# Weight preparation of a four-layer graph network split into parts between the first group's stages, with the first tokens and the adjacency at the head of the load queue

## The chip, the cores and the metric

One core of a Trainium2 chip runs the whole program. The metric is device microseconds from start to end of one execution, and the time of a kernel is the median of its runs. Before the change that is 1675.54 us, the median of three runs (1674.49 to 1675.89).

## The reference

The input x has 128 graphs of 64 nodes with 256 features, and all graphs share one adjacency matrix adj (64 x 64). Four layers follow one another, each as x = layernorm(x + layer(x)). Cut to what matters here:

```
# layer 0: three steps of a gated update, h = x at first
a = adj @ h;  av = concat(a, a)
z = sigmoid(av @ w3.T + b3 + h @ u3.T + bu3)
r = sigmoid(av @ w4.T + b4 + h @ u3.T + bu3)
hv = tanh(av @ w5.T + b5 + (r*h) @ u5.T + bu5)
h = (1-z)*h + z*hv
# layer 1: rel = adj.T * (x Wq.T)(x Wk.T).T, rows divided by their norm; rel @ (x Wv.T)
# layer 2: attention of 8 heads masked by adj (w_qkv, w_proj), then o + layernorm(o)
# layer 3: graph attention: h = x W, logits from a and leaky relu, softmax, elu(att @ h + beta*h)
```

All is in 32-bit floats.

## The kernel before, in words

**Tiling.** Two graphs fill 128 partitions, and four such pairs (512 tokens) make a group; there are 16 groups. A group passes through three streams: A is layer 0, B is layer 1 and the start of layer 2, C is the rest. The list `ORDER` at the head of the file, written out by hand, says in which order the stages of the streams come in one turn of the loop. A fourth number in an entry, "late", puts the stage one turn later. Each engine (TensorE, ScalarE, VectorE, GpSimd) walks through the same list and issues its own part of each stage (`run`, `whole_program`); semaphores tie them together. Four turns ahead of the loop and three behind it are written out straight, the loop does the rest. In the first turn only stream A of group 0 has work: turn_x and then steps 0 and 1 of layer 0. Step 2 of group 0 falls into the second turn, beside turn_x of group 1.

**A step of layer 0.** `neighbours` multiplies tokens (x_in at step 0, h_tok later) by adjT_bd, the adjacency of two graphs on a diagonal (L504). The result is rounded to ah by ScalarE (L782), and VectorE forms the rest al (L985). h is split into hh (L777) and hl (L977) in the same way. Each product of the gates is then three products of the split parts (`parts3`, L466): gate_u, gate_r, gate_z and gate_w are 12 such matmuls each. `gate_v` adds the product of u5 with r*h in full precision (L546, eight matmuls). ScalarE takes tanh (L793, L799, L805), VectorE updates h (L1002, L1005, L1008), `turn_h` transposes it (L555), and ScalarE copies it to h_tok (L818) for the next step. Accumulators of layer 0 are in psA; B uses psB and C uses psC.

**Preparation.** Ahead of the first group every engine does its part of the weight preparation. VectorE folds the two halves of w4, w3 and w5 (L937), as av holds the same matrix twice. TensorE turns u3, w4, w3, w5, u5, Wv and W (`turn_weight`, L417, four transposes each), multiplies Wq by Wk (L437, eight matmuls) and W by a (L448). ScalarE rounds each result to its high half (L740 to L760), VectorE subtracts to get the low half (L941 to L951, L968) and makes the mask, the diagonal of beta and sums of biases (L953 to L966). Then TensorE waits for p_done_act, p_done_dve and p_done_pool before its first stage. The raw weights lie in buffers that later stages use: w3, w4, w5, u3, u5 in probs and probsT, Wq, Wk, Wv and W in tr and tz, w_qkv and w_proj in y1 to y3.

**Queues.** SyncE issues all large loads in order (L278 to L295): adj to adj2 twice, u3, w4, w3, w5, u5, Wv, Wq, Wk, W, w_proj, w_qkv twice, then adj twice to adj_bd, which TensorE's first transpose needs (L423), and only then x of group 0. x of the next group waits until GpSimd has copied the block and TensorE has used it. GpSimd issues the small loads (biases, a, rows), fills several buffers and then takes part in the stages.

```
            pe.wait_ge(p_load["adjbd"].s, 32)
            nc.tensor.transpose(psA[:, 0, 0:P], adj_bd[:, :], ident[:, :]).then_inc(p_turned.s, 1)
...
            pe.wait_ge(p_done_act.s, 1)
            pe.wait_ge(p_done_dve.s, 1)
            pe.wait_ge(p_done_pool.s, 1)
```

Of the kernel before, what the change touches and what calls it, by code (L numbers as in the profile page):

```python
# [22 lines left out]
ALU = mybir.AluOpType  # L23
# [3 lines left out]
P = 128  # L27
# [3 lines left out]
MASKED = -3.0e38  # L31
# [35 lines left out]
def gnn_kernel(nc, x, adj, w3, w3_b, u3, u3_b, w4, w4_b, w5, w5_b, u5, u5_b, Wq, Wk, Wv,  # L67
# [5 lines left out]
    H = D // P  # L73
# [8 lines left out]
    with ExitStack() as ctx:  # L82
# [3 lines left out]
        def sig(name, per=0):  # L86
# [81 lines left out]
        Wq_in, Wk_in, Wv_in, W_in = (  # L168
            b[:, k, :].rearrange("p (c i) -> p c i", c=H) for b in (tr, tz) for k in range(2))
# [18 lines left out]
        p_small = sig("p_small")  # L188
# [88 lines left out]
        def _(sp):  # L277
            sp.dma_start(adj2[0:N, :], adj).then_inc(p_load["adj2"].s, 16)  # L278
            sp.dma_start(adj2[N:P, :], adj).then_inc(p_load["adj2"].s, 16)
            for dst, src, n in ((u3_in, u3, "u3"), (w4_in, w4, "w4"), (w3_in, w3, "w3"), (w5_in, w5, "w5"),  # L280
                                (u5_in, u5, "u5"), (Wv_in, Wv, "wv"), (Wq_in, Wq, "wq"), (Wk_in, Wk, "wk"),
                                (W_in, W, "W"), (wp_in, w_proj, "wp")):
                sp.dma_start(dst, src.rearrange("(c p) i -> p c i", p=P)).then_inc(p_load[n].s, 16)
            for c in range(H):
                sp.dma_start(qkv_in[c], w_qkv[c * P:(c + 1) * P, :]).then_inc(p_load["qkv"].s, 16)
# [23 lines left out]
            for g in range(3):  # L309
                run_ahead(g, None)  # L310
# [102 lines left out]
        def _(pe):  # L413
# [9 lines left out]
            nc.tensor.transpose(psA[:, 0, 0:P], adj_bd[:, :], ident[:, :]).then_inc(p_turned.s, 1)  # L423
            pe.wait_ge(p_load["u3"].s, 16)
            turn_weight(psA[:, 1, :], u3_in)
            for k, (bank, src) in enumerate(((psC[:, 0, :], w4_in), (psC[:, 1, :], w3_in), (psB[:, 0, :], w5_in))):
                pe.wait_ge(p_fold.s, k + 1)
                turn_weight(bank, src)
            pe.wait_ge(p_load["u5"].s, 16)
            turn_weight(psB[:, 1, :], u5_in)  # L430
            pe.wait_ge(p_load["wv"].s, 16)
            turn_weight(psB[:, 2, :], Wv_in)
            pe.wait_ge(p_load["wq"].s, 16)
            pe.wait_ge(p_load["wk"].s, 16)
            for i in range(H):
                for c in range(H):
                    last = nc.tensor.matmul(psB[:, 3, i * D:(i + 1) * D], Wq_in[:, c, i * P:(i + 1) * P],  # L437
                                            Wk_in[:, c, :], start=(c == 0), stop=(c == H - 1))
            last.then_inc(p_turned.s, 1)
# [757 lines left out]
```

## Time and profile before

| | |
|---|---|
| median of three runs | 1675.54 us |
| the profiled execution | 1676.58 us |
| span of its instructions | 1674.8 us |
| mean granted TensorE clock | 0.968 |
| TensorE, VectorE, ScalarE, GpSimd busy | 92%, 65%, 52%, 17% |

The profiled execution is one of its own, 1.04 us above the median. The span goes from its first to its last instruction, and 1.8 us lie around it. In rows of the trace PE is TensorE's matmuls, PEld its weight loads, DVE is VectorE, ACT is ScalarE, POOL is GpSimd and SPq is SyncE's issuing. L504 is line 504 of the kernel. What stands in square brackets is the engine's idle time before the instruction and what ended it. "Granted clock" 1.00 is 2.4 GHz and 0.50 is 1.2 GHz.

### The profile page before, as it was taken

The page shows a single profiled execution, that of the slowest core. Times are in us where ns is not written, and L with a number is a line of the kernel's source. Part 1 is how long each engine was busy: PE and PEld are TensorE (multiplying, and loading weights), DVE is VectorE, ACT ScalarE, POOL GpSimd, SP SyncE. Part 2 cuts the span into 40 slices and gives each one's busy share as a digit, 9 for nine tenths or more (in the row PEclk, how much of TensorE's full clock was granted, in tenths as well). Part 3 has the DMA queues.
Part 4 walks back from the last instruction along what each step waited for, and adds up shares of the span by engine and source line. Part 5 has one row for each costly group of instructions (what it writes and reads, how often), then busy time and mean ns, then how long its engine had stood idle before and what let it go on. Part 6 is the DMA issues. An engine that isn't in the chain of part 4 may idle for free.

```text
span 1674.8 us, 28735 instructions
## 1 busy us (share of the span) xinstructions
PE 1536.9 (92%) x11149; PEld 1253.8 (75%) x11149; DVE 1082.0 (65%) x2438; ACT 871.6 (52%) x1568; POOL 278.0 (17%) x293
## 2 busy tenths in 40 slices
PE   3889899999999999999999999999999999999763
PEld 3667687877878787778878787787878778787652
DVE  2444765857577685857668585857758575875743
ACT  2344454555555555555555555555645555565432
POOL 4001020212112021211202021210202121120311
PEclk9989999999999999999999999999999999999785
DMA  3000000000000000000000000000000000000000
GB/s 124 13 13 0 14 1 1 26 2 26 1 0 25 0 25 0 25 0 0 25 0 25 0 25 0 11 14 0 25 0 25 0 25 0 0 13 1 14 14 13
DMA packets 20888, 22.00 MB, mean 13 GB/s; under 512 B 1552, under 2 KB 19728, under 8 KB 20848
## 3 DMA queue, kind: packets, MB, share of 16 engines
q1 hardware_dynamic: 20224, 21.04, 3.9%
q8 instruction: 28, 0.46, 0.1%
q0 software_dynamic: 624, 0.40, 0.1%
q14 instruction: 12, 0.10, 0.0%
HBM read 13.05 MB, written 8.39 MB: 13 GB/s over the span
## 4 chain that ended last, share of the span: by engine, by line
PE 71%; DVE 16%; ACT 7%; issue 3%; DMA 1%; POOL 1%; SPq 1%; DVEq 0%; ACTq 0%; POOLq 0%
PE psA L466 32%; PE psB L466 6%; PE psB L481 5%; PE psA L546 5%; PE psA L504 4%; PE psC L481 3%; DVE th L1005 3%; DVE h L1008 3%; DVE th L1002 3%; PE psB L607 3%; ACT vbd L879 2%; PE psB L565 2%; PE psC L720 2%; PE psB L618 2%; PE psC L466 2%
## 5 line engine op out<-in xcount | busy, mean ns | idle before, releaser
L1002 DVE TENSOR_TENSOR th<-th,h 128x512 f32<-128x512 f32 x96 | 66.0, 688 | 212.3 <-ACT th L805 212.3
L546 PE MATMUL psA<-tr,u5t 128*128 128x512 f32 x384 | 172.5, 592 | 0.0
L406 POOL TENSOR_TENSOR pre<-pre,y 128x512 f32<-128x512 f32 x32 | 41.8, 1325 | 683.5 <-DVE pre L1161 683.5
L805 ACT ACTIVATE th<-psA,bias_h 128x512 f32<-128x512 f32 x96 | 66.0, 688 | 151.3 <-PE psA L546 150.9
L546 PEld LDWEIGHTS psA<-tr,u5t 128*128 128x128 f32 x384 | 71.6, 189 | 71.7 <-issue 69.0
L787 ACT COPY tz<-psA 128x512 f32<-128x512 f32 x96 | 56.0, 584 | 95.4 <-PE psA L466 95.4
L504 PE MATMUL psA<-adjT_bd,h_tok 128*128 128x128 f32 x512 | 74.3, 306 | 26.8 <-ACT h_tok L818 26.8
L990 DVE SCALAR_TENSOR_TENSOR tr<-tr,h 128x512 f32<-128x512 f32 x96 | 65.1, 689 | 51.4 <-ACT tr L793 50.6
L777 ACT CAST hh<-h 128x512 fp32r<-128x512 f32 x96 | 58.2, 624 | 77.1 <-DVE h L1008 77.1
L466 PE MATMUL psA<-hh,u3h 128*128 128x512 f32 x192 | 82.1, 428 | 12.3 <-DVE al L985 11.5
L793 ACT ACTIVATE tr<-psA,bias_r 128x512 f32<-128x512 f32 x96 | 65.8, 686 | 52.3 <-PE psA L466 51.6
L799 ACT ACTIVATE tz<-tz,bias_z 128x512 f32<-128x512 f32 x96 | 69.0, 720 | 43.9 <-DVE tz L996 42.5
L504 PEld LDWEIGHTS psA<-adjT_bd,h_tok 128*128 128x128 f32 x512 | 68.3, 215 | 29.5 <-ACT h_tok L818 29.5
L823 ACT ACTIVATE y<-pre,ln_nbC,ln_rsC 128x256 f32<-128x256 f32 x128 | 66.6, 593 | 44.2 <-POOL ln_nbC L373 44.2
L369 POOL TENSOR_TENSOR ln_rsC<-ln_veC,minus_half 128x4 f32<-128x4 f32 x48 | 48.7, 1014 | 233.9 <-DVE ln_nmC L1038 233.9
L996 DVE TENSOR_TENSOR tz<-psA,tz 128x512 f32<-128x512 f32 x96 | 66.1, 688 | 30.3 <-PE psA L466 30.3
L985 DVE TENSOR_TENSOR al<-psA,ah 128x512 fp32r<-128x512 f32 x96 | 63.4, 684 | 33.6 <-ACT ah L782 33.4
L1053 DVE TENSOR_TENSOR yTl<-psB,yTh 128x512 fp32r<-128x512 f32 x64 | 41.3, 685 | 61.8 <-ACT yTh L842 61.8
L977 DVE TENSOR_TENSOR hl<-h,hh 128x512 fp32r<-128x512 f32 x96 | 74.6, 790 | 9.6 <-ACT hh L777 7.0
L782 ACT CAST ah<-psA 128x512 fp32r<-128x512 f32 x96 | 56.4, 587 | 45.5 <-PE psA L504 42.7
L466 PE MATMUL psA<-ah,w5h 128*128 128x512 f32 x192 | 78.1, 407 | 0.0
L466 PE MATMUL psA<-ah,w3h 128*128 128x512 f32 x192 | 77.5, 403 | 0.0
(241 smaller groups left out, 4584.2 us busy)
## 6 DMA issues: line engine op xcount, KB each, us to landing
x_in<-in_x_dram SPq DMA_DIRECT2D x16, 512.0 KB, 4.1
out_dram<-y SPq DMA_DIRECT2D x16, 512.0 KB, 3.1
probs<-in_L_gnn_w_w_dram SPq DMA_DIRECT2D x2, 512.0 KB, 5.4
y<-in_L_gnn_w_qkv_dram SPq DMA_DIRECT2D x2, 384.0 KB, 11.1
probsT<-in_L_gnn_u_w_dram SPq DMA_DIRECT2D x2, 256.0 KB, 6.1
probsT<-in_L_gnn_w_w_dram SPq DMA_DIRECT2D x1, 512.0 KB, 7.2
tz<-in_L_gnn_Wv_dram SPq DMA_DIRECT2D x1, 256.0 KB, 9.0
tr<-in_L_gnn_Wq_dram SPq DMA_DIRECT2D x1, 256.0 KB, 9.0
```

Source lines behind the costliest of these rows:

```text
L466: last = nc.tensor.matmul(out, w_[:, c, cols], x_[:, c, :], start=start and n == 0, stop=stop and n == 3 * H - 1, skip_group_check=reopened)
L481: last = nc.tensor.matmul(out, x_[:, c, rows], w_[:, c, cols], start=n == 0, stop=n == 3 * H - 1)
L504: last = nc.tensor.matmul(psA[:, f, t * P:(t + 1) * P], src[:, t, f * P:(f + 1) * P], adjT_bd[:, :], start=True, stop=True)
L546: last = nc.tensor.matmul(dst, u5t[:, c, cols], rh[:, c, :], start=False, stop=(c == H - 1))
L793: nc.scalar.activation(tr[:, f, :], psA[:, f, :], ACT.Tanh, bias=bias_r[:, f:f + 1], scale=0.5).then_inc(tr_ready.s, 1)
L799: nc.scalar.activation(tz[:, f, :], tz[:, f, :], ACT.Tanh, bias=bias_z[:, f:f + 1], scale=0.5).then_inc(tz_ready.s, 1)
L805: nc.scalar.activation(th[:, f, :], psA[:, f, :], ACT.Tanh, bias=bias_h[:, f:f + 1]).then_inc(th_ready.s, 1)
L823: nc.scalar.activation(dst[:, t, :], src[:, t, :], ACT.Identity, bias=ln_nb[s][:, t:t + 1], scale=ln_rs[s][:, t:t + 1]).then_inc(ln_out[s] ...
L977: TT(hl[:, f, :], h[:, f, :], f32(hh[:, f, :]), ALU.subtract).then_inc(hl_ready.s, 1)
L990: nc.vector.scalar_tensor_tensor(out=rh[:, f, :], in0=tr[:, f, :], scalar=1.0, in1=h[:, f, :], op0=ALU.add, op1=ALU.mult).then_inc(rh_read ...
L996: TT(tz[:, f, :], psA[:, f, :], tz[:, f, :], ALU.add).then_inc(zsum_ready.s, 1)
L1002: TT(th[:, f, :], th[:, f, :], h[:, f, :], ALU.subtract).then_inc(d_ready.s, 1)
```

## The change

The preparation no longer stands in one block. It becomes five pseudo-stages of a stream "P" in ORDER, which run for group 0 alone: prep_gates after neighbours of step 0 (weights of layer 0), prep_b after gate_v of step 0 (Wv, Wq x Wk, W), prep_b_low after turn_h of step 0, prep_c after gate_z of step 1 (w_qkv, w_proj, W's halves, mask), and prep_done after turn_h of step 1. The gates of step 0 get waits of their own on the halves of their weights. SyncE issues x of group 0 first, then adj_bd, then the weights in the old order, and adj2 last. Wq, Wk, Wv and W are loaded to pre2 and pre, as tr and tz are in use by then; their preparation results, and the turned adjacency, go to other banks of psB and psC. Of VectorE's part the old lines are left out below; the same operations stand in the new functions, the biases' sums in prep_gates.

```diff
--- before.py
+++ after.py
...
+    ("B", "attend", 0, 1), ("B", "divide", 0, 1), ("A", "turn_x", 0, 0), ("A", "neighbours", 0, 0), ("P", "prep_gates", 0, 0),
...
+    ("A", "gate_v", 0, 0), ("P", "prep_b", 0, 0), ("A", "update", 0, 0), ("B", "products_t", 0, 0), ("C", "residual2", 0, 0),
...
+    ("A", "turn_h", 0, 0), ("P", "prep_b_low", 0, 0), ("B", "products_v", 0, 0), ("B", "relate", 0, 0), ("C", "stats", 1, 0),
...
+    ("B", "normalise_y", 0, 0), ("A", "gate_z", 1, 0), ("P", "prep_c", 0, 0), ("C", "products_s", 0, 0), ("B", "turn_y", 1, 0),
...
+    ("A", "turn_h", 1, 0), ("P", "prep_done", 0, 0),
...
-        Wq_in, Wk_in, Wv_in, W_in = (
-            b[:, k, :].rearrange("p (c i) -> p c i", c=H) for b in (tr, tz) for k in range(2))
+        Wq_in, Wk_in, Wv_in, W_in = (b[:, 2 * k:2 * k + 2, :] for b in (pre2, pre) for k in range(2))
...
-                g = i + {"A": 3, "B": 2, "C": 1}[stream] - late
+                g = i + {"P": 3, "A": 3, "B": 2, "C": 1}[stream] - late
+                if stream == "P" and not first(g):
+                    continue
...
-            sp.dma_start(adj2[0:N, :], adj).then_inc(p_load["adj2"].s, 16)
-            sp.dma_start(adj2[N:P, :], adj).then_inc(p_load["adj2"].s, 16)
...
+            turn_x(0, 0)
+            sp.wait_ge(p_adj0.s, 1)
+            for b in range(2):
+                sp.dma_start(adj_bd[b * N:(b + 1) * N, b * N:(b + 1) * N], adj).then_inc(p_load["adjbd"].s, 16)
...
-            sp.wait_ge(p_adj0.s, 1)
-            for b in range(2):
-                sp.dma_start(adj_bd[b * N:(b + 1) * N, b * N:(b + 1) * N], adj).then_inc(p_load["adjbd"].s, 16)
...
-            for g in range(3):
+            sp.dma_start(adj2[0:N, :], adj).then_inc(p_load["adj2"].s, 16)
+            sp.dma_start(adj2[N:P, :], adj).then_inc(p_load["adj2"].s, 16)
+            for g in range(1, 3):
...
+            nc.tensor.transpose(psB[:, 3, 0:P], adj_bd[:, :], ident[:, :]).then_inc(p_turned.s, 1)
+
+            def prep_gates(g, n):
+                pe.wait_ge(p_load["u3"].s, 16)
+                turn_weight(psB[:, 2, :], u3_in)
+                for k, (bank, src) in enumerate(((psC[:, 0, :], w4_in), (psC[:, 1, :], w3_in), (psB[:, 0, :], w5_in))):
+                    pe.wait_ge(p_fold.s, k + 1)
+                    turn_weight(bank, src)
+                pe.wait_ge(p_load["u5"].s, 16)
+                turn_weight(psB[:, 1, :], u5_in)
+
+            def prep_b(g, n):
+                pe.wait_ge(p_hi.s, 3)
+                pe.wait_ge(p_lo.s, 2)
+                pe.wait_ge(p_load["wv"].s, 16)
+                turn_weight(psB[:, 2, :], Wv_in)
+                pe.wait_ge(p_load["wq"].s, 16)
+                pe.wait_ge(p_load["wk"].s, 16)
+                for i in range(H):
+                    for c in range(H):
+                        last = nc.tensor.matmul(psB[:, 3, i * D:(i + 1) * D], Wq_in[:, c, i * P:(i + 1) * P],
+                                                Wk_in[:, c, :], start=(c == 0), stop=(c == H - 1))
+                last.then_inc(p_turned.s, 1)
+                pe.wait_ge(p_load["W"].s, 16)
+                turn_weight(psC[:, 0, :], W_in)
+
+            def prep_b_low(g, n):
+                pe.wait_ge(p_hi.s, 9)
+                pe.wait_ge(p_lo.s, 3)
+                pe.wait_ge(p_load["a"].s, 32 * H)
+                for i in range(H):
+                    for c in range(H):
+                        last = nc.tensor.matmul(psC[:, 1, 2 * i:2 * i + 2], WT[:, c, i * P:(i + 1) * P],
+                                                a_sb[:, :, c], start=(c == 0), stop=(c == H - 1))
+                last.then_inc(p_wa.s, 1)
+
+            def prep_done(g, n):
+                pe.wait_ge(p_done_act.s, 1)
+                pe.wait_ge(p_done_dve.s, 1)
+                pe.wait_ge(p_done_pool.s, 1)
+
+            def gate_weights(g, step, hi, lo):
+                if first(g) and step == 0:
+                    pe.wait_ge(p_hi.s, hi)
+                    pe.wait_ge(p_lo.s, lo)
...
+                elif first(g):
+                    pe.wait_ge(p_hi.s, 1)
...
+                gate_weights(g, step, 2, 1)
+                gate_weights(g, step, 3, 2)
+                gate_weights(g, step, 4, 3)
+                gate_weights(g, step, 5, 4)
+                gate_weights(g, step, 6, 4)
...
+            nc.scalar.copy(adjT_bd[:, :], psB[:, 3, 0:P]).then_inc(p_hi.s, 1)
+
+            def prep_gates(g, n):
+                for k, (dst, bank) in enumerate(((u3h, psB[:, 2, :]), (w4h, psC[:, 0, :]), (w3h, psC[:, 1, :]),
+                                                 (w5h, psB[:, 0, :]))):
+                    act.wait_ge(p_turned.s, k + 2)
+                    nc.scalar.copy(whole(dst), bank).then_inc(p_hi.s, 1)
+                act.wait_ge(p_turned.s, 6)
+                nc.scalar.mul(whole(u5t), psB[:, 1, :], 0.5).then_inc(p_hi.s, 1)
+
+            def prep_b(g, n):
+                for k, (dst, bank) in enumerate(((wvh, psB[:, 2, :]), (mh, psB[:, 3, :]))):
+                    act.wait_ge(p_turned.s, k + 7)
+                    nc.scalar.copy(whole(dst), bank).then_inc(p_hi.s, 1)
+                act.wait_ge(p_turned.s, 9)
+                nc.scalar.copy(WT.rearrange("p c o -> p (c o)"), psC[:, 0, :]).then_inc(p_hi.s, 1)
+
+            def prep_c(g, n):
+                act.wait_ge(p_load["qkv"].s, 32)
+                for c in range(H):
+                    nc.scalar.copy(qkvh[:, c, :], qkv_in[c]).then_inc(p_hi.s, 1)
+                act.wait_ge(p_load["wp"].s, 16)
+                nc.scalar.copy(wph[:, :, :], wp_in).then_inc(p_hi.s, 1)
+                nc.scalar.copy(w3gh[:, :, :], W_in).then_inc(p_hi.s, 1)
+                act.wait_ge(p_wa.s, 1)
+                nc.scalar.copy(wa32[:, :, :].rearrange("p c w -> p (c w)"), psC[:, 1, 0:2 * H]).then_inc(p_wa_sb.s, 1)
+                act.wait_ge(p_wa_sb.s, 1)
+                act.wait_ge(p_was0.s, 2)
+                nc.scalar.copy(first32(was_h), wa32[:, :, :]).then_inc(p_hi.s, 1)
+
+            def prep_done(g, n):
+                act.wait_ge(p_hi.s, 14)
+                act.sem_inc(p_done_act.s, 1)
+                act.wait_ge(p_done_dve.s, 1)
...
+                if first(g) and step == 0:
+                    act.wait_ge(p_sums.s, 5)
...
+            def fold(w_, n):
                 dve.wait_ge(p_load[n].s, 16)
                 TT(w_[:, :, 0:D], w_[:, :, 0:D], w_[:, :, D:2 * D], ALU.add).then_inc(p_fold.s, 1)
...
+
+            def low(hi, lo, src, k):
+                dve.wait_ge(p_hi.s, k)
+                TT(lo, src, f32(hi), ALU.subtract).then_inc(p_lo.s, 1)
+
+            def prep_gates(g, n):
+                fold(w4_in, "w4")
+                fold(w3_in, "w3")
+                fold(w5_in, "w5")
+                low(whole(u3h), whole(u3l), psB[:, 2, :], 2)
+                dve.wait_ge(p_load["bias"].s, 80 * H)
+                TT(bias_z[:, :], biases[:, 0, :], biases[:, 3, :], ALU.add).then_inc(p_sums.s, 1)
+                TT(bias_r[:, :], biases[:, 1, :], biases[:, 3, :], ALU.add).then_inc(p_sums.s, 1)
+                TT(bias_h[:, :], biases[:, 2, :], biases[:, 4, :], ALU.add).then_inc(p_sums.s, 1)
+                low(whole(w4h), whole(w4l), psC[:, 0, :], 3)
+                dve.wait_ge(p_sums.s, 3)
+                nc.vector.tensor_scalar(bias_z[:, :], bias_z[:, :], 0.5, None, ALU.mult).then_inc(p_sums.s, 1)
+                nc.vector.tensor_scalar(bias_r[:, :], bias_r[:, :], 0.5, None, ALU.mult).then_inc(p_sums.s, 1)
+                low(whole(w3h), whole(w3l), psC[:, 1, :], 4)
+                low(whole(w5h), whole(w5l), psB[:, 0, :], 5)
+
+            def prep_b_low(g, n):
+                low(whole(wvh), whole(wvl), psB[:, 2, :], 7)
+                low(whole(mh), whole(ml), psB[:, 3, :], 8)
+
+            def prep_c(g, n):
+                dve.wait_ge(p_load["adj2"].s, 32)
+                nc.vector.tensor_scalar(mask_add[:, :], adj2[:, :], 0.0, MASKED, ALU.is_equal, ALU.mult).then_inc(p_small.s, 1)
+                dve.wait_ge(p_load["beta"].s, 16)
+                dve.wait_ge(p_ident.s, 1)
+                for b in range(2):
+                    rows = slice(b * N, (b + 1) * N)
+                    nc.vector.tensor_scalar(beta_eye[rows, :], ident[rows, rows], beta_col[rows, 0:1], None, ALU.mult
+                                            ).then_inc(p_small.s, 1)
+                for c in range(H):
+                    low(qkvh[:, c, :], qkvl[:, c, :], qkv_in[c], 10 + c)
+                low(wph[:, :, :], wpl[:, :, :], wp_in, 12)
+                low(w3gh[:, :, :], w3gl[:, :, :], W_in, 13)
+                low(first32(was_h), first32(was_l), wa32[:, :, :], 14)
+
+            def prep_done(g, n):
+                dve.wait_ge(p_load["rows"].s, 48)
+                dve.wait_ge(p_lo.s, 11)
+                dve.wait_ge(p_small.s, 3)
+                dve.sem_inc(p_done_dve.s, 1)
+                dve.wait_ge(p_done_act.s, 1)
...
```

## Rows read from the trace of the kernel before

**Rows 1.** The page: span, and TensorE's busy time, share and instructions.

```profile
span 1674.8 us, 28735 instructions
...
PE 1536.9 (92%) x11149; PEld 1253.8 (75%) x11149; DVE 1082.0 (65%) x2438; ACT 871.6 (52%) x1568; POOL 278.0 (17%) x293
```

**Rows 2.** The chain that ended last: start us, us, what.

```profile
10.98 11.44 DMA adj_bd<-in_adj_dram
```

**Rows 3.** SyncE's queue, timeline: start us, us of issuing, what.

```profile
0.74 0.56 SPq L278 DMA_DIRECT2D adj<-in_adj_dram  x1
...
4.15 0.54 SPq L283 DMA_DIRECT2D probsT<-in_L_gnn_u_w_dram  x1
...
11.83 30.31 SPq L295 DMA_DIRECT2D x_in<-in_x_dram  x2
```

**Rows 4.** DMA issues, KB, us to landing: stretches 40:60, 2.55:3.05, 4.1:4.7, 6.5:7.1.

```profile
x_in<-in_x_dram SPq DMA_DIRECT2D x1, 512.0 KB, 3.4
...
probs<-in_L_gnn_w_w_dram SPq DMA_DIRECT2D x1, 512.0 KB, 4.6
...
probsT<-in_L_gnn_u_w_dram SPq DMA_DIRECT2D x1, 256.0 KB, 8.8
...
biases<-in_L_gnn_u_b_dram POOLq DMA_DIRECT2D x2, 0.5 KB, 5.2
```

**Rows 5.** Timeline, group 0, step 0: start us, us, engine, line, what.

```profile
36.12 1.94 PE L492 MATMUL psA<-ident,x_in 128*128 128x128 f32 x8 [4.10 <-ACTq L763]
...
41.36 0.58 PE L466 MATMUL psA<-hh,u3h 128*128 128x512 f32 x1
...
41.78 0.39 PE L466 MATMUL psA<-hh,u3l 128*128 128x512 f32 x1
...
42.32 0.69 DVE L985 TENSOR_TENSOR al<-psA,ah 128x512 fp32r<-128x512 f32 x1 [1.01 <-ACT ah L782]
...
44.58 0.39 PE L466 MATMUL psA<-ah,w4h 128*128 128x512 f32 x1
...
52.82 3.59 PE L546 MATMUL psA<-tr,u5t 128*128 128x512 f32 x8
```

**Rows 6.** Timeline, weight preparation.

```profile
23.65 1.92 PE L417 MATMUL psC<-ident,probs 128*128 128x128 f32 x8
...
27.91 1.90 PE L437 MATMUL psB<-tr 128*128 128x256 f32 x8
...
29.65 0.60 PE L417 MATMUL psA<-ident,tz 128*128 128x128 f32 x4
...
30.80 1.58 ACT L751 CAST qkvh<-y 128x768 fp32r<-128x768 f32 x2
...
33.51 0.20 ACT L760 CAST was_h<-wa 128x4 fp32r<-128x4 f32 x1
...
34.03 0.69 DVE L951 TENSOR_TENSOR w3gl<-tz,w3gh 128x512 fp32r<-128x512 f32 x1
```

**Rows 7.** Timeline, between step 0 and step 1.

```profile
56.45 0.69 ACT L805 ACTIVATE th<-psA,bias_h 128x512 f32<-128x512 f32 x1 [1.03 <-PE psA L546]
...
59.10 0.69 DVE L1008 SCALAR_TENSOR_TENSOR h<-th,h 128x512 f32<-128x512 f32 x1
...
60.35 1.06 ACT L818 COPY h_tok<-psA 128x512 f32<-128x512 f32 x2
```

**Rows 8.** Timeline, end of step 1.

```profile
74.18 0.72 ACT L799 ACTIVATE tz<-tz,bias_z 128x512 f32<-128x512 f32 x1 [0.65 <-DVE tz L996]
...
77.92 0.69 ACT L805 ACTIVATE th<-psA,bias_h 128x512 f32<-128x512 f32 x1 [3.02 <-PE psA L546]
...
78.64 0.69 DVE L1002 TENSOR_TENSOR th<-th,h 128x512 f32<-128x512 f32 x1 [4.49 <-ACT th L805]
```

**Rows 9.** Windows: busy us by engine (count), PEclk, DMA share, GB/s.

```profile
36.10:41.40 5.30, 5.28 (x25) 5.08 (x25) 1.98 (x3) 2.79 (x5) 0.00 (x0) 0.50 0.00 0
...
62.00:62.50 0.50, 0.50 (x5) 0.50 (x4) 0.00 (x0) 0.00 (x0) 0.00 (x0) 0.54 0.00 0
```

More of the change, by code:

```diff
@@ L187, in gnn_kernel @@
         p_wa_sb = sig("p_wa_sb")
-        p_small = sig("p_small")
+        p_small, p_sums = sig("p_small"), sig("p_sums")
         p_done_act, p_done_dve, p_done_pool = sig("p_done_act"), sig("p_done_dve"), sig("p_done_pool")
@@ L422, in _ @@
             pe.wait_ge(p_load["adjbd"].s, 32)
[L423 to L439, printed above, removed]
-            pe.wait_ge(p_load["W"].s, 16)
@@ L441, in _ @@
-            pe.wait_ge(p_hi.s, 1)
-            turn_weight(psA[:, 0, :], W_in)
-            pe.wait_ge(p_hi.s, 9)
-            pe.wait_ge(p_load["a"].s, 32 * H)
-            pe.wait_ge(p_lo.s, 1)
-            for i in range(H):
-                for c in range(H):
-                    last = nc.tensor.matmul(psA[:, 1, 2 * i:2 * i + 2], WT[:, c, i * P:(i + 1) * P],
-                                            a_sb[:, :, c], start=(c == 0), stop=(c == H - 1))
-            last.then_inc(p_wa.s, 1)
@@ L724, in _ @@
             whole_program(pe, dict(
+                prep_gates=prep_gates, prep_b=prep_b, prep_b_low=prep_b_low, prep_done=prep_done,
                 turn_x=turn_x, neighbours=neighbours, gate_u=gate_u, gate_r=gate_r, gate_z=gate_z, gate_w=gate_w, gate_v=gate_v, turn_h=turn_h,
@@ L735, in _ @@
             act.wait_ge(p_turned.s, 1)
-            nc.scalar.copy(adjT_bd[:, :], psA[:, 0, 0:P]).then_inc(p_hi.s, 1)
-            for k, (dst, bank) in enumerate(((u3h, psA[:, 1, :]), (w4h, psC[:, 0, :]), (w3h, psC[:, 1, :]),
-                                             (w5h, psB[:, 0, :]))):
-                act.wait_ge(p_turned.s, k + 2)
-                nc.scalar.copy(whole(dst), bank).then_inc(p_hi.s, 1)
-            act.wait_ge(p_turned.s, 6)
-            nc.scalar.mul(whole(u5t), psB[:, 1, :], 0.5).then_inc(p_hi.s, 1)
@@ L744, in _ @@
-            for k, (dst, bank) in enumerate(((wvh, psB[:, 2, :]), (mh, psB[:, 3, :]))):
-                act.wait_ge(p_turned.s, k + 7)
-                nc.scalar.copy(whole(dst), bank).then_inc(p_hi.s, 1)
-            act.wait_ge(p_turned.s, 9)
-            nc.scalar.copy(WT.rearrange("p c o -> p (c o)"), psA[:, 0, :]).then_inc(p_hi.s, 1)
-            act.wait_ge(p_load["qkv"].s, 32)
-            for c in range(H):
-                nc.scalar.copy(qkvh[:, c, :], qkv_in[c]).then_inc(p_hi.s, 1)
-            act.wait_ge(p_load["wp"].s, 16)
@@ L922, in _ @@
             whole_program(act, dict(
+                prep_gates=prep_gates, prep_b=prep_b, prep_c=prep_c, prep_done=prep_done,
                 turn_x=turn_x, neighbours=neighbours, gate_u=gate_u, gate_r=gate_r, gate_z=gate_z, gate_v=gate_v, update=update,
@@ L950, in _ @@
-            dve.wait_ge(p_hi.s, 13)
-            TT(w3gl[:, :, :], W_in, f32(w3gh[:, :, :]), ALU.subtract).then_inc(p_lo.s, 1)
-            dve.wait_ge(p_load["adj2"].s, 32)
-            nc.vector.tensor_scalar(mask_add[:, :], adj2[:, :], 0.0, MASKED, ALU.is_equal, ALU.mult).then_inc(p_small.s, 1)
-            dve.wait_ge(p_load["beta"].s, 16)
-            dve.wait_ge(p_ident.s, 1)
-            for b in range(2):
-                rows = slice(b * N, (b + 1) * N)
-                nc.vector.tensor_scalar(beta_eye[rows, :], ident[rows, rows], beta_col[rows, 0:1], None, ALU.mult
-                                        ).then_inc(p_small.s, 1)
@@ L967, in _ @@
-            dve.wait_ge(p_hi.s, 14)
-            TT(first32(was_l), wa32[:, :, :], f32(first32(was_h)), ALU.subtract).then_inc(p_lo.s, 1)
-            dve.wait_ge(p_load["rows"].s, 48)
-            dve.wait_ge(p_lo.s, 11)
-            dve.wait_ge(p_small.s, 8)
-            dve.sem_inc(p_done_dve.s, 1)
+            def low(hi, lo, src, k):
[16 more added lines that the diff above has]
+                low(whole(w5h), whole(w5l), psB[:, 0, :], 5)
@@ new lines, in prep_b_low @@
+            def prep_b_low(g, n):
[10 more added lines that the diff above has]
+                                            ).then_inc(p_small.s, 1)
+                for c in range(H):
+                    low(qkvh[:, c, :], qkvl[:, c, :], qkv_in[c], 10 + c)
+                low(wph[:, :, :], wpl[:, :, :], wp_in, 12)
+                low(w3gh[:, :, :], w3gl[:, :, :], W_in, 13)
+                low(first32(was_h), first32(was_l), wa32[:, :, :], 14)
@@ L1163, in _ @@
             whole_program(dve, dict(
+                prep_gates=prep_gates, prep_b_low=prep_b_low, prep_c=prep_c, prep_done=prep_done,
                 turn_x=turn_x, neighbours=neighbours, gate_r=gate_r, gate_z=gate_z, update=update, turn_h=turn_h,
```

45 lines of the change are left out of this document (5 added, 40 removed), and 5 rows, old and new, of the table ORDER.

## The prediction

> **What bounds the kernel now.** I read the page first. The span is 1674.8 us and TensorE is busy for 92% of it [rows 1]. That busy share says where the middle of the program is limited, but the change touches nothing in the loop, so the question is only how early the loop's chain starts, and whether what is put into it makes it longer.
>
> The chain of waits answers the first half. Its early part has one large piece that no engine works in: 11.44 us of the load of adj_bd, ending at 22.42, and the first transposes of tokens start only at 36.12, after TensorE has been idle for 4.1 us [rows 2, 5]. The reader is to see two delays in a row: about 22.5 us of loads, then 13.6 us in which all weights are turned, rounded and split, while nothing of group 0 runs. The issues on SyncE's queue tell why the first is so long: the queue starts at 0.74 and the block of first tokens goes out at 11.83 (the row joins it with the second block, issued some 30 us later), behind everything else [rows 3]. The adjacency is needed by TensorE's very first transpose, and it stands just ahead of those tokens, so the first work waits for over four megabytes of weights.
>
> The timeline of the first group shows the second half. After its start at 36.12 the group is a chain of stages that need one another: tokens turned, neighbours, 48 gate products, eight of u5, tanh, update, turn. The gate products begin at 41.36 and u5's at 52.82 [rows 5]. No other group runs beside it, so ScalarE and VectorE have holes: ScalarE is free from the end of its second tz tanh at 74.90 to 77.92 [rows 8].
>
> **The change, part by part.** I call X the start of the first token transpose: 36.12 now.
>
> *Loads.* x goes first, then the adjacency, then the weights in the old order. The 512 KB block lands 3.4 us after its issue when the queues are quiet, and the first 512 KB weight needed 4.6 us while the queues were starting [rows 4]. From an issue at 0.74 that gives 4.1 to 5.3. I take the later, since it too is a transfer in the first microseconds; the two adjacency pieces, 32 KB together, follow at its heels. Add 0.3 us for the adjacency's transpose: X = 5.6. Bounds: 4.4, and 7.0 if it fares like a load with others ahead of it. The fit in "DMA: Bandwidth & Descriptors", Anatomy of one DMA, of the Trainium skill, about 2 us plus bytes over 436 GB/s (made for loads issued by GpSimd), would land x at an estimated 3.9, which would make the sum 1.4 us smaller; no load in this case's first microseconds was that quick.
>
> *Up to the gates.* From X to the end of the neighbours' products is 5.24 us (36.12 to 41.36), and VectorE is through with its second al at 42.32 + 0.69, that is X + 6.9 [rows 5]. Both stay. Then comes prep_gates. Its folds stand behind al on VectorE: three by 0.69 [rows 6] (the row of w3gl, the same shape, also with two inputs in SBUF), so the last ends at X + 9.0. They don't wait for loads: w5 and u5 are the fourth and fifth weights; u5 was issued at 4.15 and landed 8.8 us later, at 13.0 [rows 3, 4]. Between w4, issued after 2.55 and landed near 7.2, and u5 lie 1.25 MB in 5.8 us, so x's 512 KB ahead of it cost 2.3 us at most; that would be 15.3, against the X + 9.6 = 15.2 at which it is wanted. But x moves while the queues would still be empty, so I take 14 and no wait. The u biases landed 5.2 us after issues that end by 7.2, at 12.4 [rows 4]; they are wanted at 15. TensorE turns w5 after its fold and then u5, four transposes each: 0.60 us at the faster rate, 0.96 at the slower (eight in 1.92) [rows 6]. By then TensorE has been at work almost without a stop for six microseconds, as it had from 22.6 to the faster rows; I take 0.60. So the gates begin at X + 9.05 + 1.2 = X + 10.25, that is 15.85, against 41.36. The low halves of w4, w3 and w5 come on VectorE within three more 0.69 us, ahead of the stages that need them (each gate stage takes 2.75 us).
>
> *The gates of step 0.* Now the 48 products take 11.46 us, as the first pair is slow (0.42 apart) and a wait for al stands between. From 44.58 to 52.82 there are 36 steps, 0.229 each [rows 5]. In the changed kernel al is long there, so 48 by 0.229 = 11.0. The products of u5 begin at 26.85 instead of 52.82: **26.0 us earlier**.
>
> *prep_b* comes after gate_v. TensorE turns wv (0.60), multiplies Wq by Wk (eight in 1.90) and turns W (0.60): 3.1 us in a hole, as the update of h is done only at 59.79, 2.7 us after the second th tanh at 57.14 [rows 6, 7]. ScalarE pays more: its casts of wv, m (the product) and W must wait for these products, and the last, near 0.6 us, ends around 60.0 in today's times. Only then come hh twice and the h_tok copies, which now start at 60.35 [rows 7]; they would start at about 61.1. **+0.8.** Bounds: nothing, and +2 if the three casts fall one after another behind the last product. prep_b_low puts two 0.69 us subtractions on VectorE and eight small products on TensorE behind the update; they lie under the h_tok copies and the neighbours' products. If that cover is gone they cost 1.4.
>
> *The clock.* TensorE's granted clock falls to 0.50 at 62.0, after the sparse stretch of the update (0.54 is the mean of the half microsecond in which it fell) [rows 9], and neighbours and first gates run slow until it rises. prep_b fills that stretch. I count **-0.4**, between -0.9 and nothing.
>
> *prep_c* follows gate_z of step 1. On ScalarE it is what now stands from 30.80 to 33.71, 2.9 us [rows 6], and the hole is 74.90 to 77.92, 3.0 us [rows 8]: it fits. VectorE's subtractions trail the casts: w3gl ended 3.92 after the first cast began (34.72 against 30.80), then was_l. From 74.90 that gives about 79.0, where the first update starts at 78.64 now [rows 8]. **+0.4.** Bounds: 0 and 2.
>
> *prep_done* is a handshake after turn_h of step 1, where all three engines pass within a microsecond and wait for h_tok anyway: **+0.1**, at most 0.5.
>
> *Sum:* -26.0 + 0.8 - 0.4 + 0.4 + 0.1 = **-25.1**. After it every stage has its old neighbours in its old order, and the chain to the end moves as a block. The second block of tokens waits for POOL's copy, and POOL still has its fills to do first; it isn't wanted until step 2 is under way. The profiled execution took 1676.58 us (span 1674.8) and would take 1651.5. The median of the three runs, 1675.54, is 1.0 lower: 1650.4.
>
> **The rivals.**
> A. *The lower clock stays through preparation and first gates.* TensorE is idle for about 1.4 us between u3's transposes and w4's, because the fold waits for al. Today it stood idle in front of group 0, and from 36.1 to 41.4 it was granted 0.50, though busy [rows 9]; the full rate is back about 5.5 us after X. If the same held from the first gate product on, w5 and u5 would cost 0.7 more and 5.5 us of products, 13 of them, would go at 0.42 instead of 0.229: 2.5 and 0.7, +3.2. Time 1653.6. Against it: today's idle stretch ahead of X, 4.1 us [rows 5], is more than twice that gap. This is the rule of "TensorE: Matmul & The Clock Gate", HAM oscillation, in the Trainium skill: idle gaps send the array back to its slow state and the next batch starts cold; the drops in rows 9 behave so.
> B. *The parts don't fit the holes.* All bounds at their far ends: prep_b 2, prep_b_low 1.4, prep_c 2, handshake 0.5, no gain from the clock. That is 5.9 against my 0.9: 1655.5. For it: casts and subtractions sit on in-order engines ahead of th and hh, which the path needs.
> C. *Slower than before.* If the sparse first group never held TensorE at the upper level, every gate product of steps 0 to 2 would go at 0.42: 144 by 0.19 = 27.5, and u5's four that lie on the path (3.59 us for eight now) by 0.45 more each, 1.8 per step, 5.4. With 25.1 gained: 1650.4 + 32.9 = 1683. It decides from about 130 slow products on, and speaks against itself: the gates of step 0 ran at the upper level today, with nothing else beside them.
> D. *No gain.* Something later in the program that doesn't depend on the start sets the end, and the 25 us return as a wait there: 1675. The only outside events are loads and stores, and a token block lands in 3.4 us.
> E. *More gain*: x lands near 4.1 and the inserted parts cost nothing: 1648.
>
> **How the numbers follow.** My forecast, 1648.5 to 1653.5, gets 0.72; A 0.11; B 0.10; C 0.02; D 0.02; E 0.03. The predicted time is the first case's. The bounds of X alone give -1.2 and +1.4. Range: 1647 to 1656, which holds E, the forecast, A and most of B. A measurement of this kernel can tell 0.2% (3.4 us) from no change. Faster by more: the forecast, A, B and E, 0.96. Same: D, 0.02. Slower: C, 0.02.
>
> **What would show it.** Right: adj_bd's transpose near 5.3; x's transposes from 5.6; folds from 12.5; gate products from 15.9, 0.229 apart from the first; u5's products at 26.9; h_tok copies of step 0 about 25 us ahead of today's; th tanh of step 1 not held by ScalarE; the first neighbours of step 2 25 us earlier; the rest of the trace the same, shifted. Wrong: x landing after 7; PEclk at 0.50 between 15 and 25; ScalarE still casting when v_ready comes; a stage whose length after 110 us differs from today's by more than 1 us.

## The result, and the profile after

The changed kernel takes 1648.84 us (median of four runs, 1647.18 to 1650.75). The kernel before takes 1675.01 in the runs beside it. The ratio is 0.9846, with a 95% interval of 0.9829 to 0.9863, so some 26 us are gone, 1.5% of the time. The profiled execution took 1650.75, with a span of 1648.9.

The page of the changed kernel, the lines that answer to [rows 1]:

```profile
span 1648.9 us, 28744 instructions
...
PE 1532.7 (93%) x11149; PEld 1249.8 (76%) x11149; DVE 1081.0 (66%) x2438; ACT 871.8 (53%) x1568; POOL 278.3 (17%) x293
```

TensorE's instruction count is the same; the work is only packed tighter. The chain that ended last, early part (start us, us, what), against [rows 2]:

```profile
1.84 4.60 DMA adj_bd<-in_adj_dram
...
7.03 1.71 PE psA L507 x8
...
33.92 0.49 ACT v L774
34.41 1.04 ACT hh L806 x2
```

The load wait at its head is 4.60 us, where it was 11.44. The issues (KB, us to landing), in stretches 0.7 to 1.2, 2.3 to 3.0, 3.05 to 3.5 and 4.6 to 5.2:

```profile
x_in<-in_x_dram SPq DMA_DIRECT2D x1, 512.0 KB, 3.4
...
adj_bd<-in_adj_dram SPq DMA_DIRECT2D x1, 16.0 KB, 4.6
...
probs<-in_L_gnn_w_w_dram SPq DMA_DIRECT2D x1, 512.0 KB, 6.0
...
probsT<-in_L_gnn_u_w_dram SPq DMA_DIRECT2D x1, 256.0 KB, 8.3
```

x is there at 4.1. The second piece of the adjacency, 16 KB issued at 1.84, takes 4.6 us and lands at 6.45. The timeline of group 0, step 0:

```profile
6.58 0.45 PE L424 MATMUL psB<-ident,adj_bd 128*128 128x128 f32 x1 [6.58 <-DMA adj_bd<-in_adj_dram]
6.82 1.91 PE L507 MATMUL psA<-ident,x_in 128*128 128x128 f32 x8
...
8.65 3.75 PE L521 MATMUL psA<-adjT_bd,x_in 128*128 128x128 f32 x16
...
12.20 0.65 PE L418 MATMUL psB<-ident,probsT 128*128 128x128 f32 x4
...
13.67 1.28 DVE L968 TENSOR_TENSOR probs<-probs 128x512 f32<-128x512 f32 x2
...
14.40 1.26 PE L418 MATMUL psC<-ident,probs 128*128 128x128 f32 x8 [1.55 <-DVE probs L968]
...
16.45 0.48 PE L481 MATMUL psA<-hh,u3h 128*128 128x512 f32 x1
...
27.54 3.59 PE L568 MATMUL psA<-tr,u5t 128*128 128x512 f32 x8
```

Against [rows 5]: tokens are turned at 6.82 (36.12), the gates start at 16.45 (41.36), u5's products at 27.54 (52.82). Note the 1.55 us in brackets: TensorE waits for a fold whose weights have long landed, because al stands before it on VectorE. The two places where parts were put on ScalarE and VectorE:

```profile
31.17 0.69 ACT L836 ACTIVATE th<-psA,bias_h 128x512 f32<-128x512 f32 x1 [1.03 <-PE psA L568]
...
34.30 1.15 ACT L806 CAST hh<-h 128x512 fp32r<-128x512 f32 x2
...
35.34 1.08 ACT L849 COPY h_tok<-psA 128x512 f32<-128x512 f32 x2
...
51.63 0.20 ACT L787 CAST was_h<-wa 128x4 fp32r<-128x4 f32 x1
...
52.06 0.69 ACT L836 ACTIVATE th<-psA,bias_h 128x512 f32<-128x512 f32 x1 [0.23 <-PE psA L568]
...
52.75 0.16 DVE L972 TENSOR_TENSOR was_l<-wa,was_h 128x4 fp32r<-128x4 f32 x1
52.83 0.68 DVE L1044 TENSOR_TENSOR th<-th,h 128x512 f32<-128x512 f32 x1
```

ScalarE was free for 3.02 us in front of this tanh before [rows 8]; of that hole prep_c leaves 0.23 us. Last, the granted clock, in windows from the h_tok copies of step 0 to the first gates of step 1: the changed kernel, then the kernel before.

```profile
35.34:39.03 3.69, 2.73 (x23) 2.45 (x22) 2.80 (x5) 2.13 (x5) 0.00 (x0) 1.00 0.00 0
```

```profile
60.35:64.44 4.09, 3.13 (x18) 2.97 (x17) 1.43 (x3) 1.65 (x4) 0.00 (x0) 0.71 0.00 0
```

The first number behind the window is its length, and the third from the end the granted clock. The stretch is 0.4 us shorter at 1.00 than at a mean of 0.71.

**Where the time went**, by landmarks of the two timelines (us, changed against before):

| landmark | before | changed | difference |
|---|---|---|---|
| first token transpose (X) | 36.12 | 6.82 | -29.30 |
| first gate product | 41.36 | 16.45 | -24.91 |
| first u5 product, step 0 | 52.82 | 27.54 | -25.28 |
| h_tok copy, step 0 | 60.35 | 35.34 | -25.01 |
| first u5 product, step 1 | 76.00 | 50.14 | -25.86 |
| first neighbours' product, step 2 | 84.89 | 59.16 | -25.73 |
| token transposes of group 1 | 109.17 | 83.43 | -25.74 |
| end of the span | 1674.8 | 1648.9 | -25.9 |

Nearly all of it is there at the first gate product, and from group 1's token transposes on the program takes as long as before (1565.5 us, 1565.6 before).

### The profile page after: what moved, and what is told of

Read it like the earlier page. It is cut to its first block, busy times and chain, and to the rows that moved or that the text cites. A ratio compares the mean times of both kernels' runs of the same rounds, so it can differ in the third digit from the quotient of the medians.

```text
span 1648.9 us, 28744 instructions
## 1 busy us (share of the span) xinstructions
PE 1532.7 (93%) x11149; PEld 1249.8 (76%) x11149; DVE 1081.0 (66%) x2438; ACT 871.8 (53%) x1568; POOL 278.3 (17%) x293
## 4 chain that ended last, share of the span: by engine, by line
PE 72%; DVE 17%; ACT 7%; issue 3%; POOL 1%; DMA 0%; DVEq 0%; ACTq 0%; SPq 0%; POOLq 0%
PE psA L481 32%; PE psB L481 6%; PE psB L496 5%; PE psA L568 5%; PE psA L521 4%; PE psC L496 3%; DVE th L1047 3%; DVE h L1050 3%; DVE th L1044 3%; PE psB L629 3%; ACT vbd L910 2%; PE psB L587 2%; PE psC L742 2%; PE psB L640 2%; PE psC L481 2%
```

## The experiments

All edits are against the changed kernel, save the first. Landmarks are from each kernel's timeline, in us from the start of its span. X is again the start of the first token transpose, "the gates" the start of the first gate product, and "the next group" is group 1.

**e1, the load order alone** (edit against the kernel before; the lines that take the same loads out of their old places are left out):

```diff
+            sp.dma_start(x_in[:, :, :], x_g[bass.ds(0, 1)].rearrange("a p t d -> (a p) t d")
+                         ).then_inc(x_loaded.s, 16)
+            sp.wait_ge(p_adj0.s, 1)
+            for b in range(2):
+                sp.dma_start(adj_bd[b * N:(b + 1) * N, b * N:(b + 1) * N], adj).then_inc(p_load["adjbd"].s, 16)
...
+            sp.dma_start(adj2[0:N, :], adj).then_inc(p_load["adj2"].s, 16)
+            sp.dma_start(adj2[N:P, :], adj).then_inc(p_load["adj2"].s, 16)
...
-            for g in range(3):
+            for g in range(1, 3):
```

> The load order of the change with the preparation left in one block. My theory: the two halves of the change need each other. The block then waits for its last loads (w_qkv, near 22.2 us) instead of the adjacency, and from the first cast of w_qkv to the first token transpose it takes 5.3 us as before (30.80 to 36.12). So the tokens are turned near 27.5 instead of 36.12: 8.5 us gained, near 1666.5 us. Rival: the halves add up, and the earlier adjacency alone gives the 16 us by which its transpose moves (22.55 to 6.58): near 1659.

Measured: 1669.13 against 1673.44, ratio 0.9968 (0.9953 to 0.9983), so 4.3 us gained where I expected 8.5. The adjacency is turned at 6.71, but X is 28.89, 7.2 us earlier than before and not 16. The theory stands against the rival: from the first cast of w_qkv (23.58) to X it takes 5.31 us as before. But the block's limit is another load than I named. Timeline of e1, TensorE:

```profile
18.97 3.61 PE L439 MATMUL psB<-tr 128*128 128x256 f32 x8 [3.16 <-DMA tr<-in_L_gnn_Wk_dram]
...
28.89 1.94 PE L494 MATMUL psA<-ident,x_in 128*128 128x128 f32 x8 [4.09 <-ACTq L765]
```

It is Wk, not w_qkv. The eight products take 3.61 us where they took 1.90 [rows 6]: TensorE waited 3.16 us for Wk, and the granted clock over these products was 0.53. Group 0 loses 1.4 more on its way to the next group's transposes (103.32 against 109.17, 5.85 gained), and between the h_tok copies and step 1's first u5 product it takes 1.5 longer than before.

**e2, the split alone.** The loads stand in the old order, adj_bd and x last:

```diff
-            turn_x(0, 0)
-            sp.wait_ge(p_adj0.s, 1)
-            for b in range(2):
-                sp.dma_start(adj_bd[b * N:(b + 1) * N, b * N:(b + 1) * N], adj).then_inc(p_load["adjbd"].s, 16)
+            sp.dma_start(adj2[0:N, :], adj).then_inc(p_load["adj2"].s, 16)
+            sp.dma_start(adj2[N:P, :], adj).then_inc(p_load["adj2"].s, 16)
...
+            sp.wait_ge(p_adj0.s, 1)
+            for b in range(2):
+                sp.dma_start(adj_bd[b * N:(b + 1) * N, b * N:(b + 1) * N], adj).then_inc(p_load["adjbd"].s, 16)
+            turn_x(0, 0)
```

> The split preparation with the old load order. My theory: the first token transpose comes when x lands, near 23.8, and from there all goes as in the changed kernel (first u5 product 20.7 us later, near 44.5). 17 us over the changed kernel, so 9 us under the one before: near 1666. Rival (the parts cost more in the stages when the chain starts late, or less as every weight is there): more than 1.5 us away from that, and then the stretch from the token transpose to the gates is no longer 9.6 us.

Measured: 1664.53 against 1673.44, ratio 0.9949 (0.993 to 0.9967). X is 22.18, the gates 8.7 us behind it, u5's products 19.8 behind:

```profile
22.18 1.97 PE L507 MATMUL psA<-ident,x_in 128*128 128x128 f32 x8 [0.52 <-DMA x_in<-in_x_dram]
...
30.89 0.48 PE L481 MATMUL psA<-hh,u3h 128*128 128x512 f32 x1
```

In the profiled execution the adjacency was there 1.3 us sooner than in the one before, and the next group's transposes stand at 97.15, 12.0 us earlier. The gates are 0.9 us nearer to X than in the changed kernel (9.63), as the neighbours' products took 2.77 us and not 3.75; otherwise the parts fit their places as there. By medians the halves alone give 4.3 and 8.9 us, and both together 26.2 (22.6 in a later set of runs, below): the early tokens are worth little while the whole block stands in front of them, and the split block is worth little while the tokens come last.

**e7, prep_b moved in front of the gates** (in ORDER; the lines are cut to the entries that move):

```diff
-("A", "gate_v", 0, 0), ("P", "prep_b", 0, 0),
+("A", "gate_v", 0, 0),
-("P", "prep_gates", 0, 0),
+("P", "prep_gates", 0, 0), ("P", "prep_b", 0, 0),
```

> prep_b moved up, directly behind prep_gates, so that the gap of the update of step 0 is empty again. My theory: its 3.1 us on TensorE now stand in front of the gates, plus up to 3 us of waiting for Wv, Wq, Wk and W to land (W near 19); in the gap the 0.3 us it cost there is returned, but the granted clock falls again around neighbours of step 1, and the stretch from the h_tok copies of step 0 to the first u5 product of step 1 is 15.6 us again and not 14.8. Rival (the 0.85 us won in that stretch has nothing to do with the clock): it stays 14.8.

Measured: 1654.62 us in one execution, with the gates at 20.08, so 3.6 us later. From the h_tok copies to the first u5 product of step 1 it is 16.66 us, neither 14.8 nor my 15.6. Windows of e7, from those copies to the first gates:

```profile
38.92:44.12 5.20, 5.20 (x26) 5.20 (x24) 2.48 (x4) 1.66 (x3) 0.00 (x0) 0.50 0.00 0
```

In ten profiles with prep_b in the gap (the changed kernel twice, e2 to e6, e8 to e10) that stretch is 14.80 or 14.81 us; with the gap empty it is 15.65 (before), 16.66 (e7) and 17.12 (e1). The rival falls. Of the 1.0 us that e7 loses beyond the kernel before, 0.6 stands ahead of the neighbours' products, which begin 1.75 us after the h_tok copy and not 1.12: prep_b_low's eight small products lie there and took 1.71 us (0.95 in the changed kernel). The 0.3 us of the gap did not come back either: from u5's products to the h_tok copy it is 7.76 us (7.80 in the changed kernel, 7.53 before), as the last transposes of h took 1.12 us where they took 0.66.

"TensorE: Matmul & The Clock Gate", HAM oscillation, in the Trainium skill says that gaps of TensorE's work return it to the lower clock and the next burst starts there; e7's row, at 0.50 behind the empty gap, agrees. In e11, below, prep_b was in place and the stretch was 15.67 all the same. Its window from the h_tok copies to the first gates:

```profile
33.72:37.69 3.97, 3.52 (x24) 3.43 (x23) 2.81 (x5) 1.67 (x4) 0.00 (x0) 0.74 0.00 0
```

So that it is the clock is shown: with the same stages there, the window is 3.69 us at 1.00 and 3.97 at 0.74, and from the gates behind it to u5's products it is 11.11 us and 11.70. That prep_b keeps the clock up holds in ten profiles of eleven.

**e8, prep_c longer by two copies** (work beyond the kernel's own, into a buffer that is free then):

```diff
                 act.wait_ge(p_load["qkv"].s, 32)
+                for c in range(H):
+                    nc.scalar.copy(th[:, c, :], qkv_in[c][:, 0:GT])
```

> Two more copies of 128x512 on ScalarE at the head of prep_c, 1.1 us together. My theory: the hole is full, 0.2 us of ScalarE are left in it, so the th tanh of step 1 comes 0.9 us later and VectorE's low halves, which trail the casts, 1.1 later: all after step 1 is 1.1 us late. Rival (the hole is wider than it looks, since the tanh waits for TensorE's products): no change in the tanh and less than 0.3 us at the first neighbours of step 2.

Measured from step 1's first u5 product: the tanh at +2.62 (changed kernel +1.92), VectorE's first update at +3.72 (+2.69), step 2 at +9.82 (+9.02). So 0.70, 1.03 and 0.80 us for 1.1 of work: the hole is full, as said. The tanh is 0.2 and step 2 0.3 under my numbers. The one execution took 1652.19.

**e3 and e4, why the adjacency lands late.** e3 issues adj_bd ahead of x; e4 lets SyncE wait for adj_bd before it issues a weight:

```diff
-            turn_x(0, 0)
             sp.wait_ge(p_adj0.s, 1)
             for b in range(2):
                 sp.dma_start(adj_bd[b * N:(b + 1) * N, b * N:(b + 1) * N], adj).then_inc(p_load["adjbd"].s, 16)
+            turn_x(0, 0)
```

```diff
                 sp.dma_start(adj_bd[b * N:(b + 1) * N, b * N:(b + 1) * N], adj).then_inc(p_load["adjbd"].s, 16)
+            sp.wait_ge(p_load["adjbd"].s, 32)
```

> The two adjacency loads issued ahead of x. In the changed kernel x landed at 4.1 and the adjacency, issued behind it, only at 6.45, which was my miss of 1.2 us. If the adjacency was late only because it stood behind x's 512 KB, it lands near 3.3 now and x, issued at 2.4, near 5.9: the first token transpose at 6.1 instead of 6.82, all 0.7 us earlier. If small rows land late wherever they stand, nothing is gained, or x's later start costs up to 1 us.

> SyncE issues no weight until the adjacency has landed. If the adjacency was late because the weights behind it share the same 16 DMA engines, it lands near 4.6 now, the token transpose starts near 5.0, but the weights start 2.5 us later, and w5 and u5 come after VectorE and TensorE want them: gates later than 16.45. If it was late behind x alone, it still lands near 6.4 and everything is later by about 4 us at the folds.

Measured, one execution each (1649.48 and 1652.21). In e3 the adjacency's last piece took 2.6 us and was turned at 4.52, but x then took 5.0 and X is 7.37, where I expected 6.1: what stands second is late, and nothing is gained. In e4 the last piece took 3.3 us and was turned at 5.32, 1.26 us earlier than in the changed kernel, though x was in front of it in both. So about that much of its 4.6 us is traffic of the weights behind it; in other profiles with the changed kernel's load order the piece took 4.3 (changed again) and 4.9 (e9). But w5 and u5 then came too late and the gates started at 18.79. Windows of e4 around them (busy us and count of PE, PEld, DVE, ACT, POOL, then PEclk, DMA share, GB/s):

```profile
17.00:18.80 1.80, 0.78 (x5) 0.78 (x5) 0.64 (x2) 0.00 (x0) 1.04 (x1) 0.50 1.01 350
18.80:21.00 2.20, 2.20 (x7) 1.79 (x6) 0.00 (x0) 0.60 (x1) 0.00 (x0) 0.50 1.07 399
```

This is rival A of the prediction in the flesh, with longer waits: TensorE stood idle 0.56 us for w5's fold and 1.95 for u5, the first gate products run at 0.50, and the 48 take 12.3 us instead of 11.1.

**e5 and e6, what stands in front of the gates.** e5 moves the adjacency's transpose and its copy behind those of x; e6 puts the three folds between VectorE's two al subtractions:

The first edit is TensorE's part of e5 in turn_x (ScalarE's copy moves likewise), the second VectorE's neighbours in e6.

```diff
+                if first(g):
+                    pe.wait_ge(p_load["adjbd"].s, 32)
+                    nc.tensor.transpose(psB[:, 3, 0:P], adj_bd[:, :], ident[:, :]).then_inc(p_turned.s, 1)
```

```diff
                 for f in range(H):
+                    if first(g) and step == 0 and f == 1:
+                        fold(w4_in, "w4")
+                        fold(w3_in, "w3")
+                        fold(w5_in, "w5")
```

> TensorE turns the tokens first and the adjacency behind them; the adjacency isn't needed before the neighbours' products. Theory (x is there at 4.1, and the wait was for the adjacency alone): tokens turned from 4.4, neighbours from 7.3 instead of 8.65, the chain up to the folds 1.3 us earlier, the gates 1.3 us earlier unless w5 or u5 (12.9) is now late; at 1.3 us earlier u5 is wanted at 14.4, so no. Rival (the folds or loads bound the gates, not the neighbours): gates stay at 16.45.

> VectorE's three folds stand between the two al subtractions instead of behind both. Theory (TensorE's 1.55 us gap between u3's and w4's transposes is the wait for folds that are held by al): the folds start at 12.0, w4 is turned from 12.9 without a gap; the second al moves from 13.06 to 14.0, before the gates need it. Gates start near 15.1 instead of 16.45, if u5 (12.9) and w5 (11.9) have landed as now: 1.3 us gained. Rival (ScalarE's casts or the low halves bound the start of the gates): under 0.5 us.

Measured, one execution each: X 4.37 in e5, gates at 15.13; in e6 X 7.09, gates at 15.17. Both gain 1.3 us at the gates, as expected, and step 2 starts at 57.60 and 57.63 (59.16). In e6 part of it is luck with the clock: X to gates was 8.1 us, while kernels without its edit took 9.63, 9.63 and 9.3 (changed, changed again, e3) or 8.5 to 8.7 (e10, e8, e2), by how soon the products sped up. The fold itself is worth some 0.5 of the 1.3, against e8: TensorE's gap shrank only from 1.55 to 0.86. The whole executions took 1650.77 (e5) and 1646.99 (e6); the changed kernel's four lie between 1647.18 and 1650.75, so single ones don't show a gain of this size.

**The changed kernel again, and three more orders.** e9 is e5 and e6 together; e10 issues the adjacency from ScalarE's queue; e11 is all three. e10's edit stands ahead of ScalarE's first wait, and the same two loads leave SyncE's queue:

```diff
+            act.wait_ge(p_adj0.s, 1)
+            for b in range(2):
+                act.dma_start(adj_bd[b * N:(b + 1) * N, b * N:(b + 1) * N], adj).then_inc(p_load["adjbd"].s, 16)
```

> The changed kernel once more, as the measure for the three beside it. Near 1648.8 us. In its first profile the neighbours' products of step 0 ran slowly to their end and took 3.55 us; in the run with the longer prep_c, the same up to there, they took 2.5. If that is only when the clock rises, this profile again has the gates at 15.6 to 16.5, and nothing else of group 0 differs by more than 0.1 us.

> x turned ahead of the adjacency and the folds between the two al subtractions, both at once. Alone they put the gates at 15.13 and 15.17 (16.45 in the changed kernel, of which up to 0.8 was the clock). My theory: the first removes 1.3 us of waiting for the adjacency, the second 0.6 us of TensorE's gap, and w5 and u5 (landing near 11.9 and 12.9) now come within half a microsecond of being wanted: gates at 14.2 to 14.6, all after step 0 2 us earlier, near 1646.8 us. Rival (the loads of w5 and u5 bound both already): gates at 15.1 as with each alone.

> The two adjacency loads issued from ScalarE's queue at the same time as x from SyncE's. If the adjacency was late because it stood behind x in one queue, it lands near 3.5 to 4 and the tokens are turned from 4.6, when x is there; the weights are issued 1.1 us earlier too, and the gates start near 13.8. If it is late because everything shares the same 16 DMA engines, it lands near 5 or later and the gain is under 1.5 us.

> Adjacency from ScalarE's queue, x turned first, folds between the two al subtractions. My theory: what is left in front of the gates is the loads: w5 and u5, issued 1.1 us earlier, land near 11 and 12, their folds, transposes and casts follow, gates at 13.0 to 13.5, three microseconds under the changed kernel, near 1645.8 us. Rival: the chain of al and folds bounds it still, gates at 14.

Measured side by side, with the kernel before at 1672.78 (the last two columns in us from the start of the span):

| kernel | median us (range) | first gate product | step 2 |
|---|---|---|---|
| changed again | 1650.18 (1649.22 to 1651.12) | 16.14 | 58.83 |
| e9 | 1648.91 (1645.48 to 1649.79) | 14.15 | 56.60 |
| e10 | 1648.48 (one execution) | 16.40 | 58.86 |
| e11 | 1648.58 (1646.57 to 1650.16) | 14.85 | 58.39 |

The changed kernel's ratio is 0.9864 (0.9847 to 0.988). e9 starts the gates 2.0 us earlier, and step 2 2.2, as the theory had it. The medians differ by 1.3 with ranges that overlap: not a gain that can be claimed. e11 missed my 13.0 to 13.5 and its rival's 14: x was turned from 4.46, but the adjacency came only at 7.49, after TensorE had waited 1.09 us for it. Of the 1.3 us that the gates gained only 0.4 is left at step 2, as the stretch told under e7 took 0.9 more. In e10 the first of my two cases falls. The adjacency was later even than the second case had it, and nothing was gained at the gates. Its issues:

```profile
x_in<-in_x_dram SPq DMA_DIRECT2D x1, 512.0 KB, 3.4
...
adj_bd<-in_adj_dram ACTq DMA_DIRECT2D x1, 16.0 KB, 5.8
```

Issued from another engine's queue the last 16 KB took 5.8 us (5.7 in e11), longer than behind x, and X is 7.94. The section "Issuing engines are not separate DMA queues" of "DMA: Bandwidth & Descriptors" in the Trainium skill says that loads of all issuing engines run on the same 16 DMA engines and interleave. The row agrees. My reading, which no run separates, is that with the weights issued 1.2 us sooner there was more to interleave with.

## Why the prediction was right, point by point

The sign, the range (1647 to 1656) and the mechanism were right: a load wait and a block in front of the first group are taken away, the inserted parts fit the holes of a group that runs alone, and the rest is shifted whole. Predicted was 1650.4, measured 1648.84, and the landmarks give -25.7 where the sum had -25.1; another 0.5 of the difference is the median before, which moved from 1675.54 to 1675.01 with the fourth run. That the sum came so close is in part luck, as its terms missed both ways:

- **X.** Predicted 5.6, measured 6.82. The failed step is "the two adjacency pieces, 32 KB together, follow at its heels". x landed at 4.1, quicker than I took it. The adjacency needed 2.3 us more; e4 puts about 1.3 of that to the weights behind it, e3 shows that the order of the two only changes which one is late. 1.2 us lost.
- **X to the gates.** Predicted 10.25, measured 9.63, and 8.6 where the clock rose sooner (e8). The folds go 0.60 us apart back to back, not the 0.69 of one alone, and end at X + 8.7; from there to the gates it is 0.9 and not 1.2. (The forecast's own rows give X + 8.96 for the folds, not the 9.05 in its sum, a slip of 0.1; and the stretch from 22.6 to the faster transposes at 29.65, from which it took the 0.60, is 7 us and not six.) The loads of w5 and u5 were in time, as said; e4 shows how near they are.
- **Gates of step 0.** 11.0 against 11.09; only the first product is slower, 0.32 us ahead of the second, and from there they go 0.23 apart.
- **prep_b.** +0.8 against +0.27. The chain shows the cast of W (v) and hh in front of h_tok, so the mechanism was right and the size was not: in today's times the last cast ended at 59.7, not 60.0, and hh's two casts took 1.04 us together so h_tok starts at 60.6 and not 61.1.
- **The clock.** -0.4 against -0.85, from h_tok of step 0 to u5 of step 1. e7 and e11 show the cause; 0.40 of it lies ahead of the first gate product and 0.45 in the gates, of whose slow first products I had counted little.
- **prep_c.** +0.4 against +0.05. ScalarE's fit was right to 0.2 us and e8 shows that it is full. VectorE's was_l began at 52.75, the moment the tanh ended, and held the first update back by 0.05.
- **prep_done.** 0.1 and 0.08.

Of the rivals, A (slow first gates) did not happen here, but it does in e4, with a longer wait in front. B would have needed full bounds everywhere. C fell: from 15 to 25 us and again from 27.5 to 50 the granted clock was 1.00. D fell with the last two landmarks. E had x's landing (4.1) and the nearly free parts right; what it left out is the adjacency, 2.3 us behind x.

One thing stays open: how fast the loop goes. From the next group's transposes to the end it is 1563.8 to 1566.6 us in the fourteen profiles, with the same instructions (1565.6 before, 1565.5 changed). The difference lies in TensorE's own busy time over that stretch: 1463.5 to 1464.1 us in the six shortest (e2, e3, e4, e6, e7, e10), 1468.0 to 1468.2 in the three longest (e5, e8, e9), for the same number of products. The windows of two groups that follow each other in the changed kernel show how:

```profile
270.81:367.01 96.20, 93.02 (x697) 76.08 (x695) 67.05 (x152) 53.77 (x97) 16.60 (x17) 1.00 0.04 12
367.01:464.36 97.35, 94.26 (x697) 77.39 (x695) 66.83 (x152) 53.77 (x97) 16.52 (x17) 0.98 0.04 11
```

From there on a group takes 96.2 us at a granted clock of 1.00, or 1.1 to 1.3 more when the clock is lower for a part of it. How many groups are the slower ones differs between the profiles. That spread swallows what e9 and e11 gain in the first group, and no run here says what sets it.

## What to carry to other kernels

Read the chain's first hundred microseconds in any kernel that prepares constants: the wait at its head names the load to move, but moving it pays only if the work behind it is freed from the block too (4 and 9 us alone, 23 to 26 together). Put the parts where the chain leaves an engine idle and measure that hole first, as work beyond a full hole comes back almost in full (0.7 to 1.0 us of 1.1 in e8). Work put into TensorE's gap can earn more than it costs (0.27 us against 0.85 here), by what the following stage gains in clock, though it did not in every run.

## What I had not expected of the hardware

- Small loads wait on everything around them: the second 16 KB of the adjacency took 2.6 us at the head of the queue, 3.3 behind x alone, 4.3 to 4.9 with weights behind it, 5.7 and 5.8 from another queue.
- In the first microseconds the granted clock of the trace reads 1.00 while the products say otherwise. The windows of the neighbours' products of step 0, the changed kernel and e8:

```profile
8.65:12.20 3.55, 3.55 (x18) 3.55 (x18) 1.98 (x3) 2.21 (x4) 3.55 (x9) 1.00 0.90 316
```

```profile
8.92:11.44 2.52, 2.52 (x17) 2.52 (x17) 1.26 (x3) 2.21 (x4) 2.52 (x6) 1.00 0.88 302
```

The same sixteen products take 3.55 and 2.52 us, both under "1.00", with the DMA engines about equally busy (0.90 and 0.88). The kernel before shows it too: eight transposes in 1.92 and four in 0.60 [rows 6]. The rate of like instructions is the better witness there.
